# A graph attention layer: where the residual rows are added to the summed messages

### Which function is being tuned?

```python
h = jnp.maximum(_layernorm(x, axis=-1), 0.0)
x = x + _L0_gnn_ref(h, edge_index, edge_attr_64, W_node, W_edge, a)

# in _L0_gnn_ref
h = (node_features @ W_node.T).reshape(num_nodes, H, HD)
att = jnp.sum(jnp.concatenate([h_src, h_tgt, e], axis=-1) * a, axis=-1)
att = jnp.where(att > 0, att, 0.2 * att)
...
w = ex / denom[tgt]
h_prime = jax.ops.segment_sum(w[:, :, None] * h_src, tgt, num_segments=num_nodes)
```

### Which lines change?

The unit-matrix product goes, and the four mask products no longer accumulate onto it. ACT's copy goes too. DVE instead adds `p_out` and `xn` and writes `o`; this is the first work of its step, ahead of the statistics. The slot of `xn` is therefore free only when that addition is done, and SP's next load of the slot waits for it.

```diff
@@ load_nodes (SP)
-                wait(sp, sums_done, s.value(1, 1 - LONG))
+                wait(sp, out_ready, s.value(1, 1 - LONG))
@@ new function (DVE)
+            def outputs(s):
+
+                b, us = place(s)
+                dve.wait_ge(sums_done, s.value(1, 1))
+
+                wait(dve, out_stored[s.at % GB], s.turns(GB, 16))
+                nc.vector.tensor_tensor(o[:, s.at % GB, :, :], bank_of_sums(s)[0][0:NT, :, :], xn[:, b, us, :],
+                                        ALU.add).then_inc(out_ready, 1)
@@ step (DVE)
+                if within(t + -COPIED):
+                    outputs(t + -COPIED)
                 if within(t):
                     statistics(t, small_part)
                     row_masks(t)
@@ step (ACT)
                     relu_rows(t)
-                s = t + -COPIED
-                if within(s):
-                    act.wait_ge(sums_done, s.value(1, 1))
-
-                    wait(act, out_stored[s.at % GB], s.turns(GB, 16))
-                    nc.scalar.copy(o[:, s.at % GB, :, :], bank_of_sums(s)[0][0:NT, :, :]).then_inc(out_ready, 1)
@@ sums (PE)
-                pe.wait_ge(node_loaded[s.at % LONG], s.turns(LONG, 16, 16))
-                nc.tensor.matmul(sums_bank[0:NT, :, :], ident[0:NT, 0:NT], xn[:, b, us, :], start=True, stop=False)
                 pe.wait_ge(v_ready, s.value(1, 1))
                 for i in range(GU):
                     last = nc.tensor.matmul(sums_bank[0:NT, i, :], mask[:, s.at % SHORT, i, :], v[:, s.at % SHORT, i, :],
-                                            start=False, stop=i == GU - 1)
+                                            start=True, stop=True)
```

### Where does the old version spend its time?

One profiled execution on the slowest core, in us unless ns is written; L12 is line 12 of the kernel. 1 busy time (PEld: TensorE's weight loads), 2 busy tenths in 40 slices (PEclk: granted clock), 3 DMA queues, 4 the chain that ended last, 5 costly groups with the idle time before them and its releaser, 6 DMA issues.

```text
span 742.5 us, 22145 instructions
## 1 busy us (share of the span) xinstructions
PE 659.2 (89%) x5575; PEld 584.2 (79%) x5575; DVE 598.1 (81%) x2578; ACT 580.8 (78%) x1676; POOL 493.4 (66%) x521
## 2 busy tenths in 40 slices
PE   1026988999999989999989999989999999999986
PEld 1015977988987878888978898877988988888854
DVE  3134667989988978999988989778999999989793
ACT  0015987998888978999969999877999999889632
POOL 3577777777777777777777777765777777772000
PEclk9999997999998998999999999989999999999998
DMA  1445777587776877777767778757777887786233
GB/s 32 67 115 136 175 166 170 121 187 184 179 184 159 186 181 163 177 177 180 177 160 181 179 184 188 183 134 163 190 184 181 185 192 183 175 187 163 71 89 77
DMA packets 211713, 118.14 MB, mean 159 GB/s; under 512 B 86619, under 2 KB 203388, under 8 KB 211568
## 3 DMA queue, kind: packets, MB, share of 16 engines
q1 hardware_dynamic: 194672, 82.96, 45.7%
q0 software_dynamic: 16896, 33.58, 21.4%
HBM read 89.68 MB, written 26.76 MB: 157 GB/s over the span
## 4 chain that ended last, share of the span: by engine, by line
PE 48%; SPq 19%; DMA 11%; issue 8%; DVE 8%; ACT 3%; POOL 2%; ACTq 0%; DVEq 0%; POOLq 0%
PE p_out L1214 10%; PE p_out L1217 9%; PE p_h L1234 9%; SPq L649 7%; PE p_att L1257 6%; PE p_src L1265 4%; DMA xs<-in_x_dram,idx 4%; PE p_att L1252 3%; SPq L646 3%; PE p_node L1270 3%; DMA xn<-in_x_dram 2%; SPq L636 2%; PE p_h L1240 2%; SPq L708 2%; SPq L655 2%
## 5 line engine op out<-in xcount | busy, mean ns | idle before, releaser
L748 POOL DMA_INDIRECT xs<-in_x_dram,idx x500 | 477.7, 955 | 163.8 <-issue 144.7
L1126 ACT ACTIVATE rs<-xs,negmean 128x128 f32<-128x128 f32 x500 | 160.7, 401 | 109.2 <-DVE negmean L879 104.0
L1217 PEld LDWEIGHTS p_out<-v,mask 128*100 128x100 f32 x944 | 121.5, 172 | 65.0 <-issue 64.4
L865 DVE BATCH_NORM_STATS2 moments<-xs 128x6 f32<-128x128 f32 x500 | 133.6, 282 | 43.6 <-DMA xs<-in_x_dram,idx 32.5
L1130 ACT ACTIVATE rn<-xn,negmean 100x128 f32<-100x128 f32 x500 | 158.9, 396 | 0.0
L1234 PE MATMUL p_h<-w_h,rsT 128*128 128x132 f32 x1000 | 143.6, 290 | 9.6 <-ACT efT L1163 9.6
L869 DVE BATCH_NORM_STATS2 moments<-xn 100x6 f32<-100x128 f32 x500 | 121.5, 277 | 35.0 <-DMA xn<-in_x_dram 34.5
L1234 PEld LDWEIGHTS p_h<-w_h,rsT 128*128 128x128 f32 x1000 | 130.9, 202 | 10.2 <-issue 10.2
L1214 PE MATMUL p_out<-xn,ident 100*100 100x512 f32 x236 | 132.0, 642 | 4.7 <-ACT o L1149 4.6
L1217 PE MATMUL p_out<-v,mask 128*100 128x128 f32 x944 | 127.3, 279 | 0.0
L1257 PE MATMUL p_att<-w_tgt,rnT 128*100 128x4 f32 x1000 | 108.3, 231 | 0.0
(11 more groups left out here) (122 smaller groups left out, 756.7 us busy)
## 6 DMA issues: line engine op xcount, KB each, us to landing
xn<-in_x_dram SPq DMA_DIRECT2D x125, 200.0 KB
out_dram<-o SPq DMA_DIRECT2D x125, 200.0 KB
ef<-in_edge_attr_dram SPq DMA_DIRECT2D x500, 32.0 KB
rel_row<-relative_node_scratch SPq DMA_DIRECT2D x125, 100.0 KB
xs<-in_x_dram,idx POOLq DMA_INDIRECT x500
same_as_before_scratch<-hs SPq DMA_DIRECT2D x4, 252.0 KB
flags<-same_as_before_scratch SPq DMA_DIRECT2D x25, 40.3 KB
hs<-in_dst_dram SPq DMA_DIRECT2D x1, 195.3 KB
```

Source lines behind the costliest of these rows:

```text
L748: gp.indirect_dma_start(out=xs[:, s.at % GB, i, :], out_offset=None, in_=x, in_offset=bass.IndirectOffsetOnAxis(ap=idx[:, b, u:u + 1], axis=0)
L865: nc.vector.bn_stats(flat[:, u, 0, :], xs[:, s.at % GB, i, :]).then_inc(stats_raw, 1)
L1126: last = nc.scalar.activation(rs[:, s.at % SHORT, i, :], xs[:, s.at % GB, i, :], ACT.Relu, scale=2.0, bias=negmean2[:, s.at % SHORT, i, 0:1])
L1217: last = nc.tensor.matmul(sums_bank[0:NT, i, :], mask[:, s.at % SHORT, i, :], v[:, s.at % SHORT, i, :], start=False, stop=i == GU - 1)
```

### What were the times without the change?

| what | value |
|---|---|
| median of 3 runs | 736.92 us (736.57 to 741.36) |
| profiled execution: its time, and the span of its records | 744.2 us, 742.5 us |
| PE busy | 659.2 us (89%) |
| DVE busy | 598.1 us (81%) |
| ACT busy | 580.8 us (78%) |
| POOL busy | 493.4 us (66%) |
| mean granted TensorE clock | 0.964 of full speed |

### What was expected?

The prediction took DVE to become the limit at some 5.4 us a step, above POOL's floor of 4.98 us. Its terms gave 737 + 27 - 5 = 759 us; it forecast 757 us, between 733 and 780.

### What happened to the run time?

The kernel now needs 28.1% more time.

| what | before | after |
|---|---|---|
| median of 4 runs | 736.75 us (734.5 to 741.36) | 944.19 us (941.46 to 947.05) |
| ratio after / before | | 1.281, 95% interval 1.273 to 1.288 |
| mean granted TensorE clock (profiled execution) | 0.964 | 0.796 |
| POOL's last gather begins | 672.6 us | 853.5 us |

The kernel became 28% slower. The two profiled executions, whose spans are 742.5 and 939.7 us, are 197.2 us apart. 180.9 us of that had come up when the last gather began, so most of the loss lies before it, in the long middle; the end after it grew from 69.9 to 86.2 us.

A forecast was written before the change was run, and what follows sets the result against it.

The forecast's parts named there:

- POOL's four gathers, 4.98 us a step, are a floor: Middle, 300 to 600 us: POOL issues four gathers a step; even an idle PE could give back only some 20 us.
- The addition takes about 674 ns of DVE: DVE's added 512-column addition with a PSUM operand, sized by the product that makes v, 674 ns.
- DVE's 4.61 us a step and the addition make 5.28 us: Middle: DVE's work exceeds the present period; with about 0.15 us idle, DVE limits at some 5.4 us, 0.25 us more.
- +27 us: Middle: 0.25 us more a step, over about 110 steps, added to the kernel's time.
- In the last 60 us the change gives back some 5 us: End, after loads: PE is busiest, 54.0 us against DVE's 43.2, so the change should give back some 5 us.
- The strongest way to the other side: DVE's slack absorbs the addition, the loop falls to POOL's floor, about 722 us; chance 0.13 for faster by over 1%.
- The sum: Whole kernel: 737 + 27 - 5 = 759 us; the forecast given was 757 us.
- Its step of 5.17 us: Present step from 300 to 600 us: 116 unit-matrix product records on PE, two a step, 58 steps in 300 us.

### Why was the prediction wrong?

**Main cause.** The addition was put ahead of the statistics of DVE's step, and there it waits for sums that PE ends one step earlier in its own program. The statistics and means behind it release ACT's relu rows and copies, and these release PE's products, which stand ahead of the next sums. So a loop over DVE, ACT and PE makes two steps a turn, in 13.9 us on average, and the middle runs at 6.9 us a step in place of 5.1 us. With the addition moved to the end of the step, and nothing else changed, the kernel took 758.5 us in place of 944.2 us: 186 us of the loss of 207 us is the place of that wait, with all that follows from it, PE's lower clock among it.

**The prediction was 757 us, between 733 and 780. Its steps:**

- *POOL's four gathers, 4.98 us a step, are a floor, so relief on PE is worth little.* The size held: with the product alone taken out, which leaves the residual out of the output, the kernel took 731.3 us, 1.1% less than before. That POOL is the floor is not shown. SP's queue, which issues the stores and all of the middle's loads but the gathers, waited for nothing from 300 to 600 us of the kernel before and took about 5.05 us a step (six of its steps from 398.44 to 428.76 us); with the product out, the chain that ended last ran through SP's queue for 43% and through POOL for 4%. No run separates the two.
- *The addition takes about 674 ns of DVE.* Right: 690 ns in the changed kernel, 680 ns at the end of the step. The Trainium skill, "VectorE: DVE Perf Modes", section "The TRN2 errata", states 691 ns for a vector addition in fp32 of 512 columns; by that figure, the trace agrees with 690 ns, here with one operand in PSUM.
- *DVE's 4.61 us a step and the addition make 5.28 us; of its idle time some 0.15 us stays, so DVE becomes the limit at 5.4 us.* This step failed. It added up DVE's work and held its waits to be what they had been; it did not ask what the new first instruction of a step waits for. In the changed kernel DVE is not the limit: it is busy 73 to 78 of 100 us in the middle, and the 118 additions from the regular bank of sums have 184.3 us of idle time ahead of them. Where the addition closes no such loop, at the end of the step, the limit is as predicted: DVE is busy 96.4% of 200 to 600 us and makes 61% of the chain that ended last. That this order's 758.5 us lie so near the 757 us forecast for the other is partly luck: from profile to profile the last gather began 12.7 us later, where the sum had +27 us, and the end grew by 1.7 us, where the sum had -5 us.
- *In the last 60 us the change gives back some 5 us.* This missed too: the end, counted from the last gather, grew from 69.9 to 86.2 us. The product alone taken out shortened it to 59.0 us, but with the addition at the end of DVE's step it was 71.6 us: DVE's addition takes back there what PE gives.
- *The strongest way to the other side was a gain, 722 us.* No way to a large loss was named, though the trace before held a sign of it, as shown below.
- *The sum* gives 759 us and the forecast was 757; no reason stands for the 2 us. Its step of 5.17 us counts PE's records from 300 to 600 us; by POOL's gathers in the same stretch the step was 5.1 us.

**How it could have been read beforehand.** The question is how far DVE runs ahead of PE. The view of one source line, from the start to 401.5 us in the kernel before, counts the instructions of the sums and of the statistics:

```profile
L1217 PE MATMUL p_out<-v,mask x408: 270/272/422, 135.1 to 398.0; 128*100 128x128 f32 x136
```

```profile
L865 DVE BATCH_NORM_STATS2 moments<-xs x276: 264/283/295, 44.9 to 398.8; 128x6 f32<-128x128 f32 x138
```

Eight products are a step's sums, and four statistics a step's sources: 408 / 8 = 51 sets of sums were done by 401.5 us, and 276 / 4 = 69 steps of statistics. The addition at the head of DVE's 70th step needs the sums of 17 steps back, the 53rd set. Two lines of the timeline of the same kernel show when the 70th step began, and when the 53rd set ran (the 52nd ran at 402.04):

```profile
401.60 0.28 DVE L865 BATCH_NORM_STATS2 moments<-xs 128x6 f32<-128x128 f32 x1
...
406.84 1.04 PE L1217 MATMUL p_out<-v,mask 128*100 128x128 f32 x8
```

406.84 + 1.04 = 407.88: at the head of that step the addition would have stood 6.3 us, more than a whole step of 5.1 us. The same reckoning for steps 21 to 115 gives a wait at each of them, of 1.6 to 7.8 us, 5.0 us on average. It shows that the wait comes, not how long the loop will then be. ACT's copy stood behind ACT's relu rows of the step, and the 118 copies had 17.9 us of idle time ahead of them in all. At the head of the step the addition could not use DVE's idle time of half a microsecond a step: the lead over PE was what kept ACT and PE supplied, and the wait took the lead away. At the end of the step it could use most of it, and the step grew only from 5.1 to 5.2 us (gathers, 200 to 600 us).

**The clock.** In the changed kernel PE idles again and again, and its clock falls. In the view of stretches (length, PE busy, granted clock, DMA share, GB/s):

```profile
496.00:499.00 3.00, 1.32 (x10) 0.94 0.59 155
499.00:503.00 4.00, 4.00 (x29) 0.50 0.71 168
503.00:507.00 4.00, 4.00 (x37) 0.50 0.26 71
507.00:510.00 3.00, 3.00 (x24) 0.69 0.45 124
510.00:512.20 2.20, 1.09 (x10) 1.00 0.58 130
512.20:515.20 3.00, 2.93 (x13) 0.52 0.57 154
...
518.20:521.00 2.80, 1.96 (x18) 1.00 0.33 88
```

From 499 to 507 us PE ran at half the full clock, the lower of its two levels (1.2 GHz of 2.4 GHz), after it had stood 2.85 us waiting for ACT and begun again at 497.68 us. The Trainium skill, "TensorE: Matmul & The Clock Gate", section "Part 1: The HAM clock gate", says that the clock follows how busy PE has lately been; by that rule, the trace agrees in the fall. The lower clock lengthens the loop: in the turn that begins at 505.44 us, the stretch from the source products to the node transposes took 515.42 - 512.27 = 3.15 us at mostly half clock, and its like one step later 519.65 - 518.03 = 1.62 us. But it is a result of the loop and not its origin. With the copy alone moved to the head of DVE's step, and the product kept, the clock was 0.879 and the time 992.9 us; with the product alone taken out it was 0.91 and the time 731.3 us. Within the loop the lower clock may well carry half of the loss. Of the 92 turns between 200 and 850 us, the 13 with a granted clock of 0.90 or more took 11.9 us on average (11.1 to 12.4), and the 12 below 0.70 took 15.1 us (14.0 to 16.1). As an estimate from these, the loop at nearly full clock takes 5.9 us a step, so of the 1.8 us by which the step grew some 0.8 us are the loop itself and 1.0 us the slower products in it. Turns that ran at a full clock may differ in more than the clock; no run held the clock fixed.

**What is left.** The rest, 758.5 us against 741.2 us of the kernel before in the same series, is most likely DVE's own added work, as its busy share suggests: with the addition just behind the means the kernel took 764.3 us, and in both orders DVE is busy over 95% of 200 to 600 us. No run took that work away by itself. So the change, as an exchange of PE's and ACT's time for DVE's, loses some 2% even in the best order that was tried.

### What carries over to other kernels?

Before work moves to another engine, ask not only how long it takes there but what it waits for at its place in that engine's program, and what stands behind it: count in the trace how many steps the new host runs ahead of the producer. An instruction that waits for the far end of a pipeline belongs behind everything that feeds the near end. When every engine idles more and all slow down together, follow one turn of the waits in the timeline before blaming an engine or a clock; a lower clock can be a result of the waits and still lengthen them.

### What did the runs show of the hardware?

- TensorE idled for 2.85 us, began again at 497.68 us at full clock, and from 499 to 507 us ran at half its full clock, although the profile shows it busy in all of these 8 us.
- DVE's plain copy of 100 x 512 from PSUM, in the kernel with the copy alone moved, took 691 ns, as long as the changed kernel's addition with a second operand from SBUF (690 ns); ACT's copy of the same bank took 574 ns in the kernel before.
